# Split q and k buffers for all blocks, stack loads on ScalarE's queue, and k ahead of q in the projection of a two-layer kernel

## What was changed

`rh` and `rl` hold all eight blocks, and the waits for stored blocks ahead of the splits are gone. In each block k is turned, split and stored ahead of q, and SyncE stores k when its own two parts are there. The stores count on semaphores of their own for k and q and for each half. The stack loads are issued from ScalarE's instruction stream: k of the first half after its work of step 7, q of the first half after step 8, and k and q of the second half at its end.

```diff
--- before.py
+++ after.py
@@ -253,8 +253,8 @@
         direct = sb("direct", [P, 2, QK])
         swapped = sb("swapped", [P, 2, QK])
         rot = sb("rot", [P, 2, QK])
-        rh = sb("rh", [P, 2, QK], F32R)
-        rl = sb("rl", [P, 2, QK], F32R)
+        rh = sb("rh", [P, TB, QK], F32R)
+        rl = sb("rl", [P, TB, QK], F32R)
         ident_loaded, turn_loaded, mask_loaded = core.sem("p0_ident_loaded"), core.sem("p0_turn_loaded"), core.sem("p0_mask_loaded")
         x_loaded = [core.sem(f"p0_x_loaded{b}") for b in range(TB)]
         w_loaded = [core.sem(f"p0_w_loaded{k}") for k in range(KT)]
@@ -266,9 +266,9 @@
         projected, multiplied, rotated = core.sem("p0_projected"), core.sem("p0_multiplied"), core.sem("p0_rotated")
         v_set, v_kept = core.sem("p0_v_set"), core.sem("p0_v_kept")
         rot_turned, rot_hi, rot_lo = core.sem("p0_rot_turned"), core.sem("p0_rot_hi"), core.sem("p0_rot_lo")
-        sent = [core.sem(f"p0_sent{i}") for i in range(2)]
+        k_sent, q_sent = ([core.sem(f"p0_{n}_sent{h}") for h in range(2)] for n in "kq")
         filled = core.sem("p0_filled")
-        parts = ((0, D, -DH0 ** -0.5, 2), (D, QK, 1.0, 3))
+        parts = ((D, QK, 1.0, 3), (0, D, -DH0 ** -0.5, 2))
 
         with nc.Block() as block:
 
@@ -287,20 +287,17 @@
                     load_x(b)
                 sp.dma_start(mask[:, :], io["mask"]).then_inc(mask_loaded, 16)
                 for b in range(TB):
-                    i, toks = b % 2, slice(b * P, (b + 1) * P)
-                    sp.wait_ge(rot_lo, 2 * (b + 1))
+                    h, toks = b // 4, slice(b * P, (b + 1) * P)
+                    sp.wait_ge(rot_lo, 2 * b + 1)
                     for part, r in ((0, rh), (1, rl)):
-                        sp.dma_start(k_scr[part, :, toks], r[:, i, D:QK].bitcast(F32)).then_inc(sent[i], 16)
+                        sp.dma_start(k_scr[part, :, toks], r[:, b, D:QK].bitcast(F32)).then_inc(k_sent[h], 16)
+                    sp.wait_ge(rot_lo, 2 * b + 2)
+                    for part, r in ((0, rh), (1, rl)):
                         sp.dma_start(q_scr[part, :, toks].rearrange("(m p) t -> p m t", p=P),
-                                     r[:, i, 0:D].bitcast(F32).rearrange("p (m t) -> p m t", t=P)).then_inc(sent[i], 16)
-                    if b % 4 == 3:
-                        half, toks = b // 4, slice(b // 4 * HALF, (b // 4 + 1) * HALF)
-                        for j in range(2):
-                            sp.wait_ge(sent[j], 128 * (half + 1))
-                        if half == 0:
-                            sp.wait_ge(filled, 2)
-                        load_stack(sp, k_stack[:, :, toks], k_scr[:, :, toks], 0, KV, (0, 0, 1), stacked[half])
-                        load_stack(sp, q_first[:, half, :, :], q_scr[:, :, toks], 0, GH, (0, 1, 0), stacked[half])
+                                     r[:, b, 0:D].bitcast(F32).rearrange("p (m t) -> p m t", t=P)).then_inc(q_sent[h], 16)
+                for h in range(2):
+                    sp.wait_ge(k_sent[h], 16 * 2 * 4)
+                    sp.wait_ge(q_sent[h], 16 * 2 * 4)
                 sp.wait_ge(mask_loaded, 16)
 
             @block.gpsimd
@@ -318,6 +315,17 @@
 
             @block.scalar
             def _(act):
+                def load_k(h):
+                    toks = slice(h * HALF, (h + 1) * HALF)
+                    act.wait_ge(k_sent[h], 16 * 2 * 4)
+                    act.wait_ge(filled, 2)
+                    load_stack(act, k_stack[:, :, toks], k_scr[:, :, toks], 0, KV, (0, 0, 1), stacked[h])
+
+                def load_q(h):
+                    toks = slice(h * HALF, (h + 1) * HALF)
+                    act.wait_ge(q_sent[h], 16 * 2 * 4)
+                    load_stack(act, q_first[:, h, :, :], q_scr[:, :, toks], 0, GH, (0, 1, 0), stacked[h])
+
                 act.wait_ge(const_set, 2)
                 for s in STEPS:
                     b = s + 1
@@ -329,10 +337,8 @@
                     b = s - 2
                     if inside(b):
                         act.wait_ge(rot_turned, b + 1)
-                        if b >= 2:
-                            act.wait_ge(sent[b % 2], 64 * (b // 2))
                         for c0, c1, scale, bank in parts:
-                            act.activation(rh[:, b % 2, c0:c1], core.banks[bank][:, 0:c1 - c0], ACT.Copy, scale=scale).then_inc(rot_hi, 1)
+                            act.activation(rh[:, b, c0:c1], core.banks[bank][:, 0:c1 - c0], ACT.Copy, scale=scale).then_inc(rot_hi, 1)
                     b = s + 3
                     if inside(b):
                         act.wait_ge(spread, b + 1)
@@ -355,6 +361,12 @@
                         act.wait_ge(projected, b + 1)
                         act.activation(v32[:, b, :, 0:DH0], core.slots[b % 2][:, QK:NW].rearrange("p (g i) -> p g i", i=DH0),
                                        ACT.Copy).then_inc(v_kept, 1)
+                    if s == TB - 1:
+                        load_k(0)
+                    if s == TB:
+                        load_q(0)
+                load_k(1)
+                load_q(1)
 
             @block.vector
             def _(dve):
@@ -376,12 +388,10 @@
                         dve.bn_aggr(mv[:, b, :], stats[:, b, :]).then_inc(spread, 1)
                     b = s - 2
                     if inside(b):
-                        if b >= 2:
-                            dve.wait_ge(sent[b % 2], 64 * (b // 2))
                         for i, (c0, c1, scale, bank) in enumerate(parts):
                             dve.wait_ge(rot_hi, 2 * b + i + 1)
-                            dve.scalar_tensor_tensor(rl[:, b % 2, c0:c1], core.banks[bank][:, 0:c1 - c0], scale,
-                                                     rh[:, b % 2, c0:c1].bitcast(F32), ALU.mult, ALU.subtract).then_inc(rot_lo, 1)
+                            dve.scalar_tensor_tensor(rl[:, b, c0:c1], core.banks[bank][:, 0:c1 - c0], scale,
+                                                     rh[:, b, c0:c1].bitcast(F32), ALU.mult, ALU.subtract).then_inc(rot_lo, 1)
                     b = s + 3
                     if inside(b):
                         dve.wait_ge(rooted, b + 1)
```

## The computation

```python
x = L0_attn_resid
x = x + _layernorm(_L0_attn_ref(_layernorm(x), Wq, Wk, Wv, Wo))     # T = 1024, D = 512
...
def _L0_attn_ref(resid, Wq, Wk, Wv, Wo):
    q = (resid @ Wq).reshape(B, T, 32, 16).transpose(0, 2, 1, 3)
    k = (resid @ Wk).reshape(B, T, 8, 16).transpose(0, 2, 1, 3)
    v = (resid @ Wv).reshape(B, T, 8, 16).transpose(0, 2, 1, 3)
    q = q * cos + _rotate_half(q) * sin
    k = k * cos + _rotate_half(k) * sin
    att = jnp.einsum('bhgqd,bhkd->bhgqk', qg, k) / math.sqrt(16)
    ...
```

## Baseline

| what | us |
|---|---|
| median of 3 runs (1807.58 to 1809.75) | 1808.19 |
| the profiled execution | 1804.6 |
| its span in the trace | 1802.9 |
| TensorE matmuls busy in the span (91%) | 1641.5 |
| VectorE busy (58%) | 1047.7 |
| ScalarE busy (45%) | 804.3 |
| GpSimd busy (37%) | 664.5 |

### Profiler output for the unedited kernel

The page is one execution under the profiler, slowest core; times in us unless marked ns, Lnnn a source line. Parts: engine busy times, 40 slices in busy tenths (PEclk is TensorE's granted clock), DMA queues, the critical chain, the costliest instruction groups (busy, mean ns, idle before and its releaser), DMA issues. The chain is left out here.

```text
span 1802.9 us, 28195 instructions
## 1 busy us (share of the span) xinstructions
PE 1641.5 (91%) x8886; PEld 1302.9 (72%) x8886; DVE 1047.7 (58%) x2355; ACT 804.3 (45%) x1811; POOL 664.5 (37%) x649
## 2 busy tenths in 40 slices
PE   6599999867999847999999999999999999999876
PEld 5455565456888636888888888888878888888765
DVE  5477777294665564545645646546555455555584
ACT  4157777643222224534544444444444354345443
POOL 4313121343333223533542542533433444344342
PEclk9789999988999969999999999999999999999988
DMA  4822120022112030001000000010010000000011
GB/s 142 146 40 39 21 31 9 24 84 83 35 53 60 17 102 30 25 7 30 23 6 29 23 12 23 23 35 6 21 31 6 23 29 12 17 12 13 1 47 47
DMA packets 72543, 63.74 MB, mean 35 GB/s; under 512 B 7203, under 2 KB 54177, under 8 KB 72460
## 3 DMA queue, kind: packets, MB, share of 16 engines
q1 hardware_dynamic: 72478, 62.93, 13.6%
HBM read 50.80 MB, written 11.69 MB: 35 GB/s over the span
## 5 line engine op out<-in xcount | busy, mean ns | idle before, releaser
L1079 POOL TENSOR_TENSOR a_probs<-a_probs,a_rinv 128x128 f32<-128x128 f32 (+7 forms) x256 | 285.6, 1147 | 598.2 <-DVE a_rinv L1271 598.2
L1288 DVE TENSOR_TENSOR a_pt_l<-bank,a_pt_h 128x256 fp32r<-128x256 f32 (+1 forms) x448 | 220.0, 499 | 387.9 <-ACT a_pt_h L1190 381.8
L1190 ACT ACTIVATE a_pt_h<-bank 128x256 fp32r<-128x256 f32 (+1 forms) x448 | 199.2, 445 | 538.3 <-PE bank L1428 537.1
L1232 DVE CUSTOM_DVE_ANT_0 a_probs<-slot,mask 128x1024 f32<-128x1024 f32 (+7 forms) x256 | 192.0, 753 | 57.5 <-PE slot L223 54.1
L1428 PE MATMUL bank<-ident,a_probs 128*128 128x128 f32 x1152 | 205.2, 278 | 15.6 <-DVE a_pt_l L1288 8.4
L727 DVE CUSTOM_DVE_ANT_0 a_junk<-slot,mask 128x128 f32<-128x128 f32 (+7 forms) x256 | 181.1, 752 | 65.0 <-PE slot L751 63.8
L1153 ACT ACTIVATE a_probs<-a_probs,a_low 128x1024 f32<-128x1024 f32 (+7 forms) x256 | 197.8, 777 | 19.2 <-DVE a_low L1232 15.9
L711 ACT ACTIVATE a_pt<-bank 128x512 f32<-128x512 f32 (+3 forms) x384 | 161.4, 499 | 57.2 <-PE bank L778 54.4
L1428 PEld LDWEIGHTS bank<-ident,a_probs 128*128 128x128 f32 x1152 | 142.9, 141 | 56.2 <-DVE a_pt_l L1288 23.5
L223 PE MATMUL bank<-a_pt_h,a_vh 128*128 128x256 f32 (+1 forms) x448 | 178.4, 398 | 0.0
L223 PE MATMUL slot<-a_kh,a_qh 128*128 128x512 f32 (+3 forms) x384 | 133.7, 348 | 12.8 <-DVE a_vt L1244 5.5
(11 more groups left out here) (309 smaller groups left out, 3616.8 us busy)
## 6 DMA issues: line engine op xcount, KB each, us to landing
wq_raw<-in_L_attn_w_q SPq DMA_DIRECT2D x32, 256.0 KB, 5.9
a_wo_raw<-in_L_attn_w_o SPq DMA_DIRECT2D x32, 256.0 KB
f_raw<-in_L_ffn_qweight_gu SPq DMA_DIRECT2D x80, 64.0 KB, 2.2
a_q_stack<-q_parts SPq DMA_DIRECT2D x30, 128.0 KB
f_raw<-in_L_ffn_qweight_down SPq DMA_DIRECT2D x10, 256.0 KB, 3.6
q_first<-q_parts SPq DMA_DIRECT2D x18, 128.0 KB, 9.0
acc<-in_L_attn_resid SPq DMA_DIRECT2D x8, 256.0 KB, 5.3
q_parts<-p_rh SPq DMA_DIRECT2D x8, 256.0 KB, 2.3
```

The lines of the kernel that those rows point to most:

```text
L1079: pool.tensor_tensor(block_of(u, b), block_of(u, b), rinv[:, u % NB, b:b + 1].to_broadcast([P, width(u, b)]), ALU.mult).then_inc(norm_done, 1)
L1190: act.activation(pt_h[:, n % 4, c:HALF], tbank[n % 2][:, c:HALF], ACT.Copy).then_inc(pt_hi, 1)
L1232: dve.tensor_tensor_reduce(block_of(u, b), slot_of(n)[:, 0:w], mask[:, T - w:T], 1.0, 3e38, ALU.add, ALU.min, low[:, i, b:b + 1]).then_inc ...
L1288: dve.tensor_tensor(pt_l[:, n % 4, c:HALF], tbank[n % 2][:, c:HALF], pt_h[:, n % 4, c:HALF].bitcast(F32), ALU.subtract).then_inc(pt_lo, 1)
```

## Measured

The kernel needs nearly the same time, 0.19% less.

| kernel | median us | runs | ratio to before, 95% interval |
|---|---|---|---|
| before, measured beside the changed one | 1809.37 | 20 | |
| changed | 1806.11 (1803.29 to 1808.71) | 20 | 0.9981 [0.9974, 0.9988] |

The change is worth 2.2 to 4.7 us (0.0012 and 0.0026 of 1809.37). The profiled execution of the changed kernel took 1805.64 us, its span is 1803.9 us. That is 1.0 us more than the span of before: the execution profiled before took 1804.6 us and was itself faster than all 20 timed ones (1807.04 us at least). So the totals of two single traces can't be compared at this size; the stretch of the change can.

The account below looks back on a forecast made before the run. The prediction took a hand-over as the bound: block 6's split waits for a store queued with the stack loads. Terms: -4.5 + 0.5 + 0.5 = -3.5, a further 0.4 for clock, so -3.9 us: 1804.3 us, range 1800.5 to 1809.0.

Parts of the forecast that it names:

- The wait that goes away: Projection's last blocks: without the buffer wait before block 6's split, TensorE turns the last block at about 62, 4.5 us earlier.
- The half microsecond: Projection's end: issuing loads in front of ScalarE's last splits delays the last block's turn by about 0.5 us.
- The last stores, the last issues and the barrier move with it: From projection to attention: these follow the earlier last turn, so attention should start near 72.5 to 73.
- The price of the later loads: First half's k load starts at 58.00 instead of 51.82; about 6 us of DMA time left empty, mostly absorbed, 0.5 us charged.
- The clock: TensorE stands idle for a shorter time at a lower granted clock: a further 0.4 us gained, an estimate.
- The slower side: Two queues' loads share saturated DMA engines evenly; second half's stacks land near 88, not 85; kernel near 1811; slower, chance 0.15.

## Afterwards

### Why the prediction came out right in its number and not in its path

The main cause of the measured gain of 2.2 to 4.7 us is that the split of q and k has a buffer for every block. Before, the split of block 6 waited 6.48 us for a stored block, so the last stores came late (66.37 and 69.44) to DMA engines that were half idle (a share of 0.55 from 66 to 74 us); now they are ready while the engines still work through the loads. With the buffers and k ahead of q, and the loads left in SyncE's queue at their old places, the kernel took 1804.84 us, 0.9970 [0.9958, 0.9982] of before, and attention started 3.8 us earlier. With the 0.93 us put back by which that execution ran late, it is 4.7 us, of which up to 2.2 can be the order's: with k ahead of q the store that the first half's loads wait for landed 2.6 us after its issue instead of 4.2, and the loads went out that much earlier. That leaves 2.5 us or more to the buffers. The move of the loads to ScalarE's stream did not help: alone it gave 0.9993 [0.9979, 1.0006] and attention no earlier than before (77.71 against 76.99). On top of the buffers its late place for the first half's loads cost 2.7 us at attention's start (75.86 against 73.19). So the full change kept 1.1 us at attention's start and 1.9 us some 40 us later.

- **The wait that goes away.** The prediction let TensorE turn the last block at about 62 instead of 66.48, less half a microsecond for issuing ahead of ScalarE's last splits. It came at 62.18, now waiting only for GpSimd's rotation, in an execution that ran 0.59 us late, so 4.9 us were won. The half microsecond did not show: ScalarE's split of block 6 began at 60.00, behind the issue of the k loads, 0.9 us later than with the loads issued early (58.56, and 0.57 us for that execution's earlier start), but TensorE's last turn and the last split came no later than there once the same 0.57 us is taken off (62.18 against 61.61, 63.55 against 62.98).
- **"The last stores, the last issues and the barrier move with it": this step failed.** The prediction put attention's start at 72.5 to 73; it came at 75.86. The last block was turned early, but the stores behind it landed late, since they shared full DMA engines with the loads: SyncE's last store took 4.22 us to issue, and the second half's loads went out at 71.95 instead of 73.17. With the two buffers kept and only the loads moved, the last turn also came at 62.17, and the loads at 73.88: 4.3 us won on TensorE gave nothing at all.
- **The price of the later loads was set far too low.** The prediction named it (about 6 us in which the DMA engines could work are left empty) and then said that the slack around the old stall absorbs most of it, with 0.5 us charged. The trace shows no slack in the changed kernel: DMA shares of 1.08, 1.11 and 1.03 in the three stretches of 4 us from 62 to 74 us. What moved from 51.82 to 58.64 is 10.3 us of full engines (1,152 KB at 115 GB/s), and the last stores share them. With the first half's loads back near 49 us and nothing else changed, the kernel took 1798.01 us, 0.9947 of before, and attention started at 70.27. With two of the first half's six loads left out, attention started at 71.51. Measured at attention's start the term was 2.7 us against the loads' old place and 5.6 us against the earliest one tried (3.0 and 5.0 with the different starts of the executions taken off), not 0.5.
- **The clock.** The prediction took 0.4 us, an estimate, for less idle time at low clock. The lead grew by 0.8 us between attention's start (1.1 us) and the issue of the third transfer of maxima, 42 us later (1.9 us), though not evenly: granted clock 0.50 against 0.60 from 70 to 87 us, then 1.00 against 0.86 from 100 to 125 us. So the 0.4 us is neither confirmed nor refuted.
- **Why the sum still came near.** Forecast -3.9 us, measured -3.4 us (1809.37 times 0.0019). The traces account for 1.9 us, or 2.5 us when the 0.59 us by which the profiled execution was late before the change could act is put back. The other 0.9 us lie within the interval of the ratio; no row shows them. The agreement of the totals is therefore partly luck: two steps missed by about 3 us at the barrier, and the clock and scatter filled part of it. The likeliest outcome named, faster by over 0.2% (0.47), was missed narrowly: 0.9981 is within 0.2% (given 0.38), and the interval reaches to both sides of that line.
- **The slower side.** The rival was that loads from two queues share full engines evenly, so that the second half's stacks land near 88. The unit that waits for them started at 83.86, 9.1 us after the last issue ended (74.74), against 9.4 us before (75.85 to 85.25). The q loads of the next unit, issued at 79.36, were not seen to hold them up.

The Trainium skill, DMA: Bandwidth & Descriptors, section "Issuing engines are not separate DMA queues", says that transfers started by different engines run on the same 16 DMA engines and interleave, and that spreading them saves only the issuing time. The traces agree: the engines are full (1.03 to 1.11) with loads on one queue and stores on the other, and the move of the loads alone gave 0.9993.

What remains open: how the gain divides between the buffers and k ahead of q. With late loads the order is worth little or nothing (0.9989 [0.9976, 1.0002] without it, against 0.9981 [0.9974, 0.9988]), and the buffers 1.4 us at attention's start by the traces but nothing by the timed medians (1807.21 us with eight buffers against 1807.15 with two, both with q ahead of k); with the loads at their old place or early, no run changes one of the two alone. Open too is how much of the low clock near 60 to 100 us each kernel would have in other executions.

### What to carry to other kernels

When a wait disappears, ask which resource is full behind it: here TensorE was 4.3 us early in front of DMA engines that had no time left, and gained nothing from that alone. Price a transfer by the rate of its own kind in the trace (115 GB/s for these loads, 310 for these stores), add up the work from the first issue to the last landing, and start the slow kind first; where the engines stayed full, that sum met the issue behind the last store within 0.5 us in three kernels and missed it by 0.7 us in a fourth. It holds only there: with the loads early the engines ran part idle at 64 us, and the last block's own work set the time. Buffers and early loads went best together: buffers for all blocks and k ahead of q gave 0.9981 of before with late loads and 0.9947 with early ones, while two buffers, q ahead of k and the loads placed early gave 0.9990. A load issued from the stream of an engine that computes can hold that engine up: there ScalarE stood idle for 4.84 us behind such a wait.

### What the runs showed of the hardware

- Larger packets were the slower ones: 2 KB packets into 16 partitions ran at 115 GB/s with the engines at a share of 1.07, 512-byte packets out of 128 partitions at 310 GB/s with 1.09.
- An issue can become long when transfers pile up: one store took 4.22 us to issue (4.68 us in the kernel before) where its like takes 0.43 to 0.51 us. It appeared on the queue of the stores even when the loads were on another queue, and no store from 50 us on took over 1 us with lighter loads, or with the loads moved forward in ScalarE's stream (issued at 49 or 52 us).
- The order of four stores changed when the last one landed: 2.6 to 2.7 us after its issue with both k stores ahead of both q stores, 4.1 to 4.4 us with k and q in turn (four kernels). No run shows why.
- A lead at a low clock can shrink and come back: 1.1 us at attention's start, 0.1 us at 108 us (second transfer of maxima issued at 108.18 against 108.27), 1.9 us at 118 us. The granted clock from 108 to 118 us was 1.00, against 0.66 in the kernel before.
